# Two-layer graph attention: the second layer's value bias moved into a product, and V's low halves moved to VectorE

**Profile.** How to read it: one execution, slowest core, us unless ns; L and a number is a source line. 1 busy time by engine, 2 the same in 40 slices (tenths; PEclk the granted TensorE clock), 3 DMA queues, 4 the chain that set the end, 5 groups by cost and what they waited for, 6 DMA issues and landing times.

```text
span 1010.9 us, 38471 instructions
## 1 busy us (share of the span) xinstructions
PE 946.9 (94%) x13696; PEld 618.4 (61%) x13696; DVE 880.5 (87%) x4428; ACT 870.2 (86%) x1865; POOL 907.4 (90%) x920
## 2 busy tenths in 40 slices
PE   4899999999999999998899999999999999999765
PEld 2456666666666666665556666666666666666432
DVE  5589999999989899987789999999999999989763
ACT  4599999999999999988788888888888888888660
POOL 3679999999999999999999999999999999999981
PEclk9999999999999999999999999999999999999877
DMA  8158999999999999999799999999999998987974
GB/s 288 55 106 176 194 191 191 200 200 186 181 191 202 175 203 186 186 193 159 151 180 184 186 166 189 181 181 194 167 194 182 179 191 174 161 169 151 174 157 110
DMA packets 510594, 179.00 MB, mean 177 GB/s; under 512 B 458306, under 2 KB 510404, under 8 KB 510404
## 3 DMA queue, kind: packets, MB, share of 16 engines
q1 hardware_dynamic: 510404, 176.56, 90.8%
HBM read 38.08 MB, written 25.17 MB: 63 GB/s over the span
## 4 chain that ended last, share of the span: by engine, by line
PE 50%; POOL 26%; issue 7%; DVE 6%; DMA 6%; SPq 3%; ACT 2%; POOLq 0%; DVEq 0%; ACTq 0%
PE ps_qk L912 19%; PE ps_v L912 17%; PE ps_o L990 7%; POOL probs L417 6%; POOL probs L411 6%; DMA probsT<-probs 5%; PE ps_s L974 4%; POOL scores L398 3%; PE ps_turn L903 2%; POOL vals L440 2%; DVE scores L723 2%; POOL xin L446 2%; DVE attn L779 1%; POOL rstd L387 1%; POOL y L423 1%
## 5 line engine op out<-in xcount | busy, mean ns | idle before, releaser
L723 DVE CUSTOM_DVE_ANT_0 scores<-ps_s,bias 128x128 f32<-128x128 f32 x1536 | 342.0, 285 | 0.0
L912 PE MATMUL ps_qk<-hT,w 128*128 128x512 f16 x1152 | 269.9, 379 | 3.4 <-DVE y L788 2.8
L557 ACT ACTIVATE scores<-scores,log_top 128x128 f32<-128x128 f32 x768 | 237.5, 392 | 6.9 <-POOL log_top L405 6.2
L411 POOL TENSOR_TENSOR probs<-scores,probs 128x768 f16<-128x768 f32 x128 | 214.0, 1672 | 5.5
L417 POOL TENSOR_TENSOR probs<-scores,probs 128x768 f16<-128x768 f32 x128 | 211.1, 1649 | 6.6 <-ACT probs L572 1.9
L912 PE MATMUL ps_v<-w,hT 128*128 128x384 f16 x1152 | 212.0, 330 | 2.5 <-issue 2.5
L398 POOL TENSOR_TENSOR scores<-scores,top 128x768 f32<-128x768 f32 x128 | 188.3, 1471 | 4.7 <-DVE top L723 4.7
L912 PEld LDWEIGHTS ps_qk<-hT,w 128*128 128x128 f16 x1152 | 112.1, 98 | 129.2 <-issue 8.2
L990 PE MATMUL ps_o<-vals,probsT 128*128 128x33 f16 x4608 | 137.8, 178 | 20.0 <-DMA probsT<-probs 16.8
L912 PEld LDWEIGHTS ps_v<-w,hT 128*128 128x128 f16 x1152 | 113.2, 99 | 69.9 <-issue 6.3
L990 PEld LDWEIGHTS ps_o<-vals,probsT 128*128 128x128 f16 x4608 | 129.0, 96 | 34.1 <-DMA probsT<-probs 27.6
(11 more groups left out here) (74 smaller groups left out, 1398.2 us busy)
## 6 DMA issues: line engine op xcount, KB each, us to landing
xin<-in_x_dram SPq DMA_DIRECT2D x64, 192.0 KB, 3.2
x<-y SPq DMA_DIRECT2D x64, 192.0 KB, 3.8
xin<-x SPq DMA_DIRECT2D x64, 192.0 KB, 3.5
out_dram<-y SPq DMA_DIRECT2D x64, 192.0 KB, 3.5
adj_in<-in_adj_dram SPq DMA_DIRECT2D x32, 256.0 KB, 3.8
probsT<-probs SPq DMA_TRANSPOSE x256, 4.0
scores<-in_L_gnn_Wv_dram SPq DMA_DIRECT2D x2, 576.0 KB, 6.8
scores<-in_L_gnn_Wq_dram SPq DMA_DIRECT2D x2, 576.0 KB, 7.4
```

The source lines that it names most:

```text
L411: nc.gpsimd.tensor_tensor(probs[:, k % 2, 1, 0:SHIFTED], scores[:, k % RING, 0:SHIFTED], probs[:, k % 2, 0, 0:SHIFTED], ALU.subtract).then ...
L557: ins = nc.scalar.activation(t, t, ACT.Exp, bias=log_top[:, k % RING, j:j + 1])
L723: ins = nc.vector.tensor_tensor_reduce(scores[:, k % RING, h, :], ps_s[:, j, P * u:P * (u + 1)], bias[:, k // BG % 2, k % BG, :], SCALES[l ...
L912: ins = nc.tensor.matmul(dst, stationary(a, t), moving(b, t), start=(row is None and t == 0 and n == 0), stop=(t == KT - 1 and n == 2))
```

**Timings so far.**

- median of three runs: 1011.7 us
- the profiled execution, its own time: 1012.64 us
- its span in the profile: 1010.9 us
- TensorE busy (products): 946.9 us, 94%
- VectorE busy: 880.5 us, 87%
- ScalarE busy: 870.2 us, 86%
- GpSimd busy: 907.4 us, 90%
- granted TensorE clock, mean: 0.977

**Computes.**

```python
def layer(x, adj, first):
    h = relu(layernorm(x))                         # no learned scale
    q, k, v = h @ Wq + bq, h @ Wk + bk, h @ Wv + bv  # layer 2: no bq, bk; transposed weights
    if first:
        s = q @ k.T / sqrt(32) + beta * adj;  s = where(adj > 0, s, -9e15)
    else:
        s = q @ k.T * 384**-0.5 + 2 * adj;    # rows whose scores are all zero give zero
    o = softmax(s) @ v                             # per head
    return x + (o if first else o @ Wo.T + bo)
```

**Modification.** All 64 graphs of layer 2 now take V's bias from a tenth product, as layer 1 does. ScalarE rounds V's high half straight from the PSUM bank and VectorE subtracts the low half from it; GpSimd's subtraction and VectorE's addition are gone. The last 12 graphs take the output bias from a product as well, in place of GpSimd's addition. The normalised rows `attn` move from SBUF into the bank of the transposes, VectorE's order in a step changes, and the steps after the last projection (`layer_of(t) is None`) get an order of their own on VectorE and ScalarE. `top` has eight slots instead of four.

```diff
--- before.py
+++ after.py
@@ constants, buffers
+ROWED_V, ROWED_O = GRAPHS + 64, PASSES - 12
-        bias_rows = sb("bias_rows", [P, D], F16)
+        bias_rows = sb("bias_rows", [P, 3, D], F16)
-        top = sb("top", [P, RING, HEADS])
+        top = sb("top", [P, 2 * RING, HEADS])
-        attn = sb("attn", [P, 2, D])
+        attn = ps_turn[:, 0:D]
+        def rowed(k):
+            return k < ROWED_V
@@ SyncE, before the loop
+                for row in (0, HD):
+                    sp.dma_start(rows32[row:row + 1, 1 + n, :], src.unsqueeze(0)).then_inc(s_small, DMA)
@@ GpSimd, step
-                    if layer_of(t - ATTEND) == 1:
+                    if layer_of(t - ATTEND) == 1 and t - ATTEND < ROWED_O:
                         add_out_bias(t - ATTEND)
-                    if layer_of(t - 1) == 1:
+                    if layer_of(t - 1) == 1 and not rowed(t - 1):
                         values_low(t - 1)
@@ ScalarE, values_high
-                if layer_of(k) == 0:
+                if rowed(k):
                     act.wait_ge(s_v, k + 1)
                     src = ps_v[:, 0:D]
@@ ScalarE, step
-                    if layer_of(t) == 1:
+                    if layer_of(t) == 1 and rowed(t):
+                        values_high(t)
+                        qk_high(t, 0)
+                    elif layer_of(t) == 1:
                         qk_high(t, 0)
                         values_high(t)
-                    if late == 1:
+                    if late == 1 and layer_of(t) == 1:
                         attn_high(t - LATE)
                     if layer_of(t) == 1:
                         qk_high(t, 1)
                     if exps:
                         exp_first(t - EXP)
                         exp_last(t - EXP)
+                    if late == 1 and layer_of(t) is None:
+                        attn_high(t - LATE)
@@ VectorE, values_low
-                if layer_of(k) == 1:
+                if not rowed(k):
                     dve.wait_ge(s_v, k + 1)
...
                 dve.wait_ge(s_v_hi, k + 1)
                 nc.vector.tensor_tensor(vals[:, k // BG % 2, k % BG, 1, :, 0:HD], heads(ps_v[:, 0:D]),
                                         vals[:, k // BG % 2, k % BG, 0, :, 0:HD], ALU.subtract).then_inc(s_vals, 1)
@@ VectorE, the last part of reciprocals is now guard
+            def guard(k):
+
+                dve.wait_ge(s_recip, k + 1)
+                dve.wait_ge(s_guard, k - GRAPHS + 1)
+                nc.vector.scalar_tensor_tensor(recip[:, :], zero_top, all_equal[:, 0:1], recip[:, :],
+                                               ALU.is_lt, ALU.mult).then_inc(s_keep, 1)
@@ VectorE, normalise (attn now in ps_turn)
+                    if layer_of(k - 1) == 1:
+
+                        dve.wait_ge(s_attn_lo, k - GRAPHS)
+                    nc.vector.tensor_tensor(heads(attn), sums, r, ALU.mult).then_inc(s_attn, 1)
@@ VectorE, finish
-                dve.wait_ge(s_xo, k - GRAPHS + 1)
+                if k < ROWED_O:
+                    dve.wait_ge(s_xo, k - GRAPHS + 1)
@@ VectorE, scale_late
+                nc.vector.tensor_scalar(bias_rows[:, 1:3, :], rows32[:, 1:3, :], WSCALE, None, ALU.mult).then_inc(s_rows, 1)
+                dve.wait_ge(s_rows, 4)
+                nc.vector.scalar_tensor_tensor(bias_rows[low, 1:3, :], rows32[low, 1:3, :], WSCALE,
+                                               bias_rows[low, 1:3, :], ALU.mult, ALU.subtract).then_inc(s_rows, 1)
@@ VectorE, step
+                elif layer_of(t) is None:
+                    if scored:
+                        scores_free(k)
+                        scores_and_tops(k, 0, SHIFTED, s_top_first)
+                        scores_and_tops(k, SHIFTED, HEADS, s_top_last)
+                    if late == 1:
+                        reciprocals(t - LATE)
+                        guard(t - LATE)
+                        normalise(t - LATE)
+                    if layer_of(t - OUT) == 1:
+                        finish(t - OUT)
+                    if late == 1:
+                        attn_low(t - LATE)
                 else:
                     if late is not None:
                         reciprocals(t - LATE)
+                    if layer_of(t + SPLIT) is not None:
+                        rows_low(t + SPLIT)
+                    if late == 1:
+                        guard(t - LATE)
+                    if late is not None:
                         normalise(t - LATE)
                     if layer_of(t) == 1:
                         values_low(t)
-                    if layer_of(t + SPLIT) is not None:
-                        rows_low(t + SPLIT)
@@ TensorE, project_values, attend, turn_rows, project_out
-                row = bias_rows[:, :] if layer_of(k) == 0 else None
+                row = bias_rows[:, layer_of(k), :] if rowed(k) else None
-                if layer_of(k) == 1:
-                    pe.wait_ge(s_v_lo, k + 1 - GRAPHS)
+                if not rowed(k):
+                    pe.wait_ge(s_v_lo, k + 1 - ROWED_V)
+                if layer_of(k - TURN - LATE) == 1:
+
+                    pe.wait_ge(s_attn_lo, k - TURN - LATE + 1 - GRAPHS)
-                row = None
+                row = bias_rows[:, 2, :] if k >= ROWED_O else None
```

More of the change, by code:

```diff
@@ L69, in two_layers @@
         qk_bias = sb("qk_bias", [P, 2, KT])
-        rows_hi = sb("rows_hi", [P, D], F16)
-        rows_lo = sb("rows_lo", [P, D], F16)
-        bias_rows = sb("bias_rows", [P, D], F16)
+        bias_rows = sb("bias_rows", [P, 3, D], F16)
         v_row = sb("v_row", [P, D])
@@ L311, in _ @@
             sp.dma_start(beta_col[:, :], beta.unsqueeze(0).to_broadcast([P, 1])).then_inc(s_small, DMA)
-            for dst, src in ((v_row[:, :], v1_bias), (o_row[:, :], o_bias)):
+            for n, (dst, src) in enumerate(((v_row[:, :], v1_bias), (o_row[:, :], o_bias))):
                 sp.dma_start(dst, src.unsqueeze(0).to_broadcast([P, D])).then_inc(s_small, DMA)
+                for row in (0, HD):
+                    sp.dma_start(rows32[row:row + 1, 1 + n, :], src.unsqueeze(0)).then_inc(s_small, DMA)
             load_adj(1)
@@ L346, in _ @@
                                     base=0, pattern=[[1, P]], channel_multiplier=-1).then_inc(s_consts, 1)
-            nc.gpsimd.memset(rows32[:, 0, :], 0.0).then_inc(s_consts, 1)
+            nc.gpsimd.memset(rows32[:, 0:3, :], 0.0).then_inc(s_consts, 1)
             def first_normaliser(k):
@@ L397, in shift @@
                 t = scores[:, k % RING, 0:SHIFTED]
-                nc.gpsimd.tensor_tensor(t, t, top[:, k % RING, 0:SHIFTED].unsqueeze(2).to_broadcast([P, SHIFTED, P]),
+                nc.gpsimd.tensor_tensor(t, t, top[:, k % (2 * RING), 0:SHIFTED].unsqueeze(2).to_broadcast([P, SHIFTED, P]),
                                         ALU.subtract).then_inc(s_shift, 1)
@@ L404, in scaled_tops @@
                 pool.nop(nofuse=True)
-                nc.gpsimd.tensor_scalar(log_top[:, k % RING, :], top[:, k % RING, SHIFTED:HEADS], -1.0,
+                nc.gpsimd.tensor_scalar(log_top[:, k % RING, :], top[:, k % (2 * RING), SHIFTED:HEADS], -1.0,
                                         math.log(PSCALE), ALU.mult, ALU.add).then_inc(s_log_top, 1)
@@ L450, in _ @@
             weight_low(2)
-            pool.wait_ge(s_small, 3 * DMA)
+            pool.wait_ge(s_small, 7 * DMA)
             nc.gpsimd.tensor_scalar(beta_col[:, :], beta_col[:, :], 1.0 / SCALES[0], 0.0, ALU.mult, ALU.add) \
@@ L586, in attn_high @@
                     act.wait_ge(s_attnT[k % 2], DMA * ((k - GRAPHS) // 2))
-                nc.scalar.activation(attn16[:, k % 2, 0, :], attn[:, k % 2, :], ACT.Copy).then_inc(s_attn_hi, 1)
+                nc.scalar.activation(attn16[:, k % 2, 0, :], attn, ACT.Copy).then_inc(s_attn_hi, 1)
             act.wait_ge(s_consts, 4)
@@ L677, in values_low @@
             def values_low(k):
-                if layer_of(k) == 1:
+                if not rowed(k):
                     dve.wait_ge(s_v, k + 1)
-                    if layer_of(k - 2) == 1:
-                        dve.wait_ge(s_v_lo, k - 1 - GRAPHS)
+                    if not rowed(k - 2):
+                        dve.wait_ge(s_v_lo, k - 1 - ROWED_V)
                     nc.vector.tensor_tensor(vals32[:, k % 2, :], ps_v[:, 0:D], v_row[:, :], ALU.add).then_inc(s_vals, 1)
@@ L724, in scores_and_tops @@
                         scores[:, k % RING, h, :], ps_s[:, j, P * u:P * (u + 1)], bias[:, k // BG % 2, k % BG, :],
-                        SCALES[layer_of(k)], LOWEST, ALU.add, ALU.max, top[:, k % RING, h:h + 1])
+                        SCALES[layer_of(k)], LOWEST, ALU.add, ALU.max, top[:, k % (2 * RING), h:h + 1])
                 if ready is not None:
@@ L752, in reciprocals @@
                 if layer_of(k) == 1:
-                    nc.vector.scalar_tensor_tensor(zero_top, top[:, k % RING, :], 0.0, sums,
+                    nc.vector.scalar_tensor_tensor(zero_top, top[:, k % (2 * RING), :], 0.0, sums,
```

(22 more changed lines are left out.)

**Effect.** Run time went up by 3.1%.

The changed kernel took 1044.35 us, median of four runs (1044.23 to 1045.72), against 1011.5 us for the kernel before on the same chip. The ratio is 1.0309, with a 95% interval of 1.0284 to 1.0334. The forecast was 1008.5 us, in a range of 1001 to 1016.

The account below looks back on a forecast made before the run. GpSimd was taken to set the pace at the change of layers, with TensorE about level afterwards. Steady part +8, change of layers -5 and tail -6 us sum to -3 us: 1008.5 us, range 1001 to 1016.

Parts of the forecast that it names:

- The tail: Steps at the end of the kernel: some four get shorter by up to about 1.8 us each, -6 us.
- one loop of the old tail: Tail: output product (2.89 us) and last addition (0.56 us) delay TensorE's next scores; the new order puts scores first.
- The steady part of layer 2: Some 55 graphs of layer 2 become limited by TensorE alone, at 0.12 to 0.16 us each: +8 us.
- The price of a bias product: On TensorE, one more 384-column product per graph costs about 0.16 us; nine took 1.46 us.
- The change of layers: Between 470 and 545 us, TensorE wins back about 7 us, less nine products of 0.16 us: -5 us.
- The opposite case: Whole kernel: extra TensorE cost and waiting, no speedup at layer change or tail; about 1018 us; slower by over 0.2%: 0.26.
- the full price of the product: Slower outcome, layer 2: TensorE pays the full 0.16 us on all 64 graphs, +10 us.
- a wait for V's bank: Slower outcome: TensorE waits for the bank, now freed by ScalarE then VectorE instead of VectorE alone; no separate size.

**Why the prediction was wrong.**

The main cause: the new order of VectorE's work in the steps after the last projection costs about 30 us. Put alone on the old kernel (with the eight slots of `top` that it needs) and with everything else as it was, it took the time to 1043.4 us in one run, where the change took 1044.35 and the old kernel 1011.5. Taken out of the changed kernel, it left 1015.53 us.

A step is measured here from one shift to the next; the shift is GpSimd's subtraction of the row maxima, once for each of the graphs 0 to 127.

**The tail, forecast 6 us faster, became about 33 us slower: this is the step that failed.** From the shift of graph 123 to the end the old kernel took 62.3 us and the changed one 94.8. The prediction looked at one loop of the old tail (output product, last addition, six score operations, next scores) and credited the new order for breaking it. The second half of the scores did move ahead of that addition. But an order that puts some work earlier puts other work later, and the prediction didn't go through what now stands behind what. Two new loops closed:

- The low half of `attn` now stands behind the last addition, and that waits for the output product. The transfer of `attn` waits for the low half, and SyncE issues the next transfers of the probabilities behind it. The next product with V needs those, and the next output product follows that product on TensorE. In the trace a round is 3.72 us of transfer, 1.21 of product with V, 0.32 + 2.38 of output product, 0.56 of addition, 0.47 of low half and 1.21 of issue. With the small gaps that is 10.3 us a step, where the old tail had 7.3. Swapping the low half and the last addition, and nothing else, brought 1044.35 down to 1021.53 us.
- The normalisation now stands behind all twelve score operations, and TensorE waits for it before its next product with V. With the first loop mended, the last two steps with scores took 9.3 and 9.7 us, and TensorE waited 19.1 us in five waits for the normalisation. With VectorE's old order, where normalisation comes first, the kernel took 1015.53 us. No run moved the normalisation alone, so that it makes up the 6 us between 1021.53 and 1015.53 is read from the trace.

The first loop also ran on behind the last shift, where the pipeline only drains: three more rounds of 10.9 to 11.9 us, one of 9.1 and two of about 8. Most of the loss lies there: that stretch took 60.0 us, where the old kernel took 33.5. The forecast counted four steps and nothing behind them. With the low half and the last addition swapped, the stretch took 40.0 us.

TensorE's mean granted clock was 0.59 of full speed behind the last shift, so mostly the lower of its two levels, 1.2 GHz of 2.4, after it had stood idle waiting for transfers: its output product took 2.4 to 2.9 us in the chain, and 1.47 us at full clock. The old tail had this too (2.89 us; a mean clock of 0.70 behind its last shift). So the low clock lengthens each round, but it was there without the loop, and the swap of two VectorE calls alone took 20 us from the stretch behind the last shift. The Trainium skill, "PSUM — Partial Sum Buffer", section "Engine vs sequencer instructions", says that the queues of ScalarE, VectorE and GpSimd are strictly first in, first out; the trace agrees, as in the changed tail the low half of `attn` (980.84 us) starts as the addition ahead of it ends, with its own input there since about 975.2 us.

**The steady part of layer 2, forecast +8 us, came out at 2 to 3 us.** Four graphs took 31.89 us before and 31.94 after, far into the layer. From graph 68 to graph 118 the shifts took 400.3 us, where they had taken 398.6; but the kernel with only VectorE's new tail order, which is the old one in this stretch, took 400.4 us too, so this 1.7 us is no more than executions differ by. What is clear is the end: from graph 118 to 123 the steps took 38.9 us in every kernel with both bias products, and 37.1 to 37.2 with neither. The mechanism was right: GpSimd stopped being the limit, and TensorE is now busy for 95.00 of 95 us. The price of a bias product was right as well: where TensorE alone sets the pace, just ahead of the tail, a step takes 7.80 us with both new products in it and 7.64 with one, where TensorE's chain of a step without them had 7.48. The size of TensorE's slack was the mis-sized term. The busy share of 93.90 of 95 us suggested 1.1 us in 95, or 0.4 us in four graphs. Four products of 0.16 us fitted in and lengthened the pace by 0.05 us at most, so the slack was some 0.6 us. With V put back on GpSimd, in a kernel with the low half of `attn` ahead of the last addition, the time was 1020.7 us, against 1021.53 with V moved: no difference beyond the noise.

**The change of layers, forecast -5 us, gave about -2.7 us** in the profiled executions. The changed kernel's lead over the old one went from 1.5 us at the shift of graph 58 to 4.2 us at that of graph 68, and TensorE's busy time in that stretch rose only from 66.56 to 67.32 of 75 us. The direction was right, the size was half. What held TensorE there was a wait for V's bank, which VectorE frees: 7.4 us in six waits between 470 and 545 us, where it had been 3.5 in three. With V put back on GpSimd this wait was 8.0 us, so it isn't the move of V that makes it; which part of the change does is open. Of the lead 2.2 us were left at graph 90, and 0.8 us at graph 123, as the last steps before the tail cost 0.2 to 0.5 us each.

**The opposite case named the wrong reason.** It was priced at 1018 us, from the full price of the product and a wait for V's bank. By its own terms, +10 us and no gain elsewhere, it comes to 1021.7 us at least. The full price was paid only in the last steps before the tail, the wait for V's bank only at the change of layers, and neither makes 1044. The range came from terms that all lay within 10 us; a reordering can lose several us in each step and was given no price of its own.

Without the two new tail orders the same change took 1014.12 us, a ratio to before of 1.0009 (0.9983 to 1.0034). So the parts that move work between engines were no gain and no loss together. The forecast's two terms for them (+8 and -5 us) also nearly cancel, but each was too large, so that this sum comes near is partly luck. In that kernel's profiled execution the stretch from the shift of graph 123 to the end took 59.4 us, 3 less than before: with the old orders the tail did get somewhat faster, in the direction of the forecast, as GpSimd no longer adds the output bias there. One execution shows this, and no run took that addition alone.

**What to carry to other kernels.**

When a change reorders one in-order engine, write down for every call that moves back who waits for it, and follow that through the other queues (a DMA issue queue too) until it returns. A loop through several queues costs its whole length in each round, though every engine in it is half idle. Price a reorder of the drain apart from the steady state, and up to the last instruction: there few graphs are in flight and little covers a latency. And moving work off an engine that is full pays only by the slack of the next one, which a busy share near 99% doesn't tell well: here it showed 0.4 us in 31.9, and 0.6 could be used.

**What the runs showed of the hardware.**

The placing of two VectorE instructions of about 0.56 us each was worth 22.8 us of 1044. They sit in a round of transfers of 3.7 us and output products of 2.4 to 2.9 us, at a mean granted clock of 0.59 behind the last shift. Issuing the transfer of `attn` kept SyncE's queue for another 1.21 us of each round.

TensorE's modelled busy time overstated how full it was. It was busy for 98.8% of a window in layer 2, yet took 2% more product time (four products of 0.16 us in 31.9 us) while the pace changed by 0.05 us in 31.9.
